# A four-layer kernel whose engines get their pieces of work in another order

### What is the reference?

```
def smooth_quant_linear(x, w):          # int8 linear, scales from column and row maxima
    s = sqrt(max(amax(|x|, axis=0), eps) / max(amax(|w|, axis=0), eps))
    xs, ws = x / s, w * s
    x_q, w_q = round(xs / x_scale), round(ws / w_scale)     # row scales, clipped at 127
    return x_q @ w_q.T * x_scale * w_scale.T

x = x + L0_xattn(layernorm(x), fside, ctx)
#   gate, up = split(smooth_quant_linear(x, fside)); smooth_quant_linear(silu(gate) * up, ctx)
x = x + L0_ffn(layernorm(x), ...)
#   h + sigmoid(h @ router) * (gelu(h @ w1 + b1) @ w2 + b2), over all 512 rows (K = 512)
x = x + L1_xattn(ctx, layernorm(x), ...)
#   in_proj, causal conv of 4 taps, silu -> u; x_proj -> dt, B, C; delta = softplus(...)
#   for 16 states n: state = state * exp(delta * A[:, n]) + delta * u * B[n]; y += state * C[n]
#   (y + D * u) * silu(z)
x = x + L1_ffn(layernorm(x), ...)
#   h = relu(x @ W1 + b1); alpha = softmax(h @ W2 + b2); sum over 8 k of alpha_k * U_k (V_k x)
```

### Which lines change?

Only the lists of POOL, ACT, PE and DVE in ORDER differ; a triple is (stage, first piece, number of pieces). The functions behind the pieces, their waits and the list of the DMA queue are the same. The four PSUM banks of main are given out in the order of PE's list, so that which piece gets which bank follows it.

```diff
-    "pool": pieces(("scan", 53, 8), ("gate_z", 0, 1), ("scan", 61, 3), ("scan_end", 0, 1), ("ln_q", 0, 1), ("soft", 0, 1),
-        ("gate_z", 1, 1), ("smooth1", 0, 1), ("scan_go", 0, 1), ("scan", 0, 1), ("weights", 0, 1), ("ln_x", 0, 1), ("scan", 1, 7),
-        ("smooth2", 0, 1), ("scan", 8, 10), ("ln_f", 0, 1), ("scan", 18, 35)),
+    "pool": pieces(("scan", 53, 6), ("gate_z", 0, 1), ("scan", 59, 4), ("ln_q", 0, 1), ("scan", 63, 1), ("scan_end", 0, 1),
+        ("soft", 0, 1), ("gate_z", 1, 1), ("smooth1", 0, 1), ("scan_go", 0, 1), ("scan", 0, 1), ("weights", 0, 1), ("ln_x", 0, 1),
+        ("scan", 1, 10), ("smooth2", 0, 1), ("scan", 11, 14), ("ln_f", 0, 1), ("scan", 25, 28)),
-    "act": pieces(("gelu1", 0, 2), ("scan", 53, 2), ("gelu1", 2, 2), ("scan", 55, 2), ("gelu1", 4, 2), ("scan", 57, 2),
-        ("gelu1", 6, 1), ("scan", 59, 2), ("gelu1", 7, 1), ("scan", 61, 1), ("ctx_t", 0, 1), ("scan", 62, 1), ("gate_z", 0, 1),
-        ("in_proj", 0, 1), ("conv", 0, 1), ("x_proj", 0, 1), ("dt_proj", 0, 1), ("soft", 0, 1), ("norm_q", 0, 1), ("gate_z", 1, 1),
-        ("scan_go", 0, 1), ("weights", 0, 1), ("scan", 0, 1), ("y_init", 0, 1), ("norm_x", 0, 1), ("xt_x", 0, 1), ("relu", 0, 1),
-        ("scan", 1, 1), ("round1", 0, 1), ("scan", 2, 1), ("relu", 1, 1), ("scan", 3, 1), ("round1", 1, 1), ("scan", 4, 1),
-        ("quant1", 0, 1), ("scan", 5, 1), ("quant1", 1, 1), ("scan", 6, 1), ("quant1", 2, 1), ("scan", 7, 2), ("relu", 2, 1),
-        ("silu", 0, 1), ("relu", 3, 1), ("mix", 0, 1), ("scan", 9, 3), ("vt", 0, 1), ("scan", 12, 1), ("round2", 0, 1),
-        ("scan", 13, 1), ("vt", 1, 1), ("round2", 1, 1), ("quant2", 0, 1), ("scan", 14, 3), ("quant2", 1, 2), ("scan", 17, 2),
-        ("vt", 2, 2), ("scan", 19, 1), ("norm_f", 0, 1), ("scan", 20, 1), ("ln_f", 0, 1), ("scan", 21, 4), ("gelu0", 0, 1),
-        ("scan", 25, 4), ("gelu0", 1, 3), ("scan", 29, 1), ("ln_f", 1, 1), ("scan", 30, 2), ("gelu0", 4, 2), ("scan", 32, 6),
-        ("keep", 0, 1), ("scan", 38, 2), ("gelu0", 6, 1), ("scan", 40, 1), ("gelu0", 7, 1), ("scan", 41, 6), ("scan", 63, 1),
-        ("scan", 47, 6)),
+    "act": pieces(("gelu1", 0, 1), ("scan", 53, 2), ("gelu1", 1, 2), ("scan", 55, 2), ("gelu1", 3, 2), ("scan", 57, 2),
+        ("gelu1", 5, 2), ("scan", 59, 1), ("gelu1", 7, 1), ("scan", 60, 2), ("ctx_t", 0, 1), ("scan", 62, 1), ("gate_z", 0, 1),
+        ("in_proj", 0, 1), ("conv", 0, 1), ("x_proj", 0, 1), ("norm_q", 0, 1), ("dt_proj", 0, 1), ("soft", 0, 1), ("gate_z", 1, 1),
+        ("scan_go", 0, 1), ("weights", 0, 1), ("scan", 0, 2), ("norm_x", 0, 1), ("y_init", 0, 1), ("xt_x", 0, 1), ("round1", 0, 1),
+        ("scan", 2, 1), ("round1", 1, 1), ("scan", 3, 1), ("relu", 0, 1), ("quant1", 0, 1), ("scan", 4, 3), ("quant1", 1, 1),
+        ("relu", 1, 1), ("quant1", 2, 1), ("scan", 7, 3), ("relu", 2, 1), ("silu", 0, 1), ("scan", 10, 1), ("relu", 3, 1),
+        ("scan", 11, 2), ("mix", 0, 1), ("scan", 13, 1), ("vt", 0, 1), ("scan", 63, 1), ("vt", 1, 1), ("scan", 14, 3),
+        ("round2", 0, 2), ("scan", 17, 5), ("quant2", 0, 1), ("scan", 22, 1), ("quant2", 1, 1), ("scan", 23, 1), ("quant2", 2, 1),
+        ("vt", 2, 1), ("scan", 24, 2), ("vt", 3, 1), ("scan", 26, 1), ("norm_f", 0, 1), ("scan", 27, 2), ("ln_f", 0, 1),
+        ("scan", 29, 2), ("gelu0", 0, 1), ("scan", 31, 3), ("gelu0", 1, 2), ("scan", 34, 2), ("ln_f", 1, 1), ("scan", 36, 1),
+        ("gelu0", 3, 2), ("scan", 37, 1), ("gelu0", 5, 1), ("scan", 38, 4), ("gelu0", 6, 1), ("scan", 42, 3), ("gelu0", 7, 1),
+        ("scan", 45, 2), ("keep", 0, 1), ("scan", 47, 6)),
-    "pe": pieces(("up1", 0, 1), ("scan", 0, 1), ("ctx_t", 0, 1), ("up1", 1, 2), ("scan", 53, 4), ("up1", 3, 3), ("scan", 57, 1),
-        ("up1", 6, 1), ("scan", 58, 2), ("up1", 7, 1), ("dn1", 0, 1), ("scan", 60, 2), ("in_proj", 0, 4), ("x_proj", 0, 1),
-        ("dt_proj", 0, 1), ("weights", 0, 1), ("dn1", 1, 3), ("cmax1", 0, 2), ("scan_go", 0, 1), ("y_add", 0, 1), ("smooth1", 0, 1),
-        ("scan", 1, 2), ("xt_x", 0, 1), ("hid", 0, 1), ("weights", 1, 1), ("hid", 1, 1), ("scan", 3, 1), ("weights", 2, 1),
-        ("hid", 2, 1), ("scan", 4, 1), ("quant1", 0, 1), ("scan", 5, 1), ("quant1", 1, 1), ("scan", 6, 1), ("quant1", 2, 1),
-        ("scan", 7, 2), ("gateup", 0, 1), ("hid", 3, 1), ("scan", 9, 1), ("mix", 0, 1), ("scan", 10, 1), ("vx", 0, 1), ("cmax2", 0, 1),
-        ("vx", 1, 1), ("smooth2", 0, 1), ("scan", 11, 1), ("vt", 0, 1), ("vx", 2, 1), ("out", 0, 1), ("vt", 1, 1), ("vx", 3, 1),
-        ("scan", 12, 4), ("quant2", 0, 1), ("scan", 16, 1), ("out", 1, 1), ("quant2", 1, 2), ("scan", 17, 1), ("down", 0, 1),
-        ("scan", 62, 1), ("scan", 18, 1), ("vt", 2, 1), ("scan", 19, 1), ("vt", 3, 1), ("out", 2, 1), ("scan", 20, 1), ("out", 3, 1),
-        ("scan", 21, 2), ("scan", 63, 1), ("ln_f", 0, 1), ("up0", 0, 2), ("scan", 23, 3), ("up0", 2, 1), ("scan", 26, 1),
-        ("ln_f", 1, 1), ("scan", 27, 1), ("up0", 3, 2), ("scan", 28, 3), ("up0", 5, 1), ("scan", 31, 2), ("up0", 6, 1),
-        ("scan", 33, 1), ("dn0", 0, 1), ("scan", 34, 5), ("up0", 7, 1), ("scan", 39, 1), ("dn0", 1, 1), ("scan", 40, 5), ("dn0", 2, 1),
-        ("scan", 45, 4), ("dn0", 3, 1), ("scan", 49, 4)),
+    "pe": pieces(("up1", 0, 1), ("scan", 53, 1), ("up1", 1, 2), ("scan", 54, 1), ("up1", 3, 1), ("scan", 0, 1), ("scan", 55, 2),
+        ("up1", 4, 1), ("ctx_t", 0, 1), ("scan", 57, 1), ("up1", 5, 1), ("scan", 58, 1), ("up1", 6, 1), ("scan", 59, 1), ("up1", 7, 1),
+        ("scan", 60, 1), ("dn1", 0, 1), ("scan", 61, 1), ("in_proj", 0, 4), ("x_proj", 0, 1), ("weights", 0, 1), ("dt_proj", 0, 1),
+        ("dn1", 1, 2), ("weights", 1, 1), ("cmax1", 0, 1), ("dn1", 3, 1), ("weights", 2, 1), ("cmax1", 1, 1), ("scan_go", 0, 1),
+        ("y_add", 0, 1), ("smooth1", 0, 1), ("scan", 1, 1), ("xt_x", 0, 1), ("scan", 2, 2), ("hid", 0, 1), ("quant1", 0, 1),
+        ("hid", 1, 1), ("scan", 4, 2), ("quant1", 1, 1), ("scan", 6, 2), ("quant1", 2, 1), ("scan", 8, 1), ("gateup", 0, 1),
+        ("hid", 2, 1), ("scan", 9, 1), ("hid", 3, 1), ("scan", 10, 3), ("mix", 0, 1), ("vx", 0, 1), ("cmax2", 0, 1), ("vx", 1, 1),
+        ("scan", 13, 2), ("vt", 0, 1), ("scan", 15, 1), ("smooth2", 0, 1), ("vt", 1, 1), ("vx", 2, 1), ("scan", 16, 1), ("vx", 3, 1),
+        ("scan", 17, 1), ("out", 0, 1), ("scan", 18, 1), ("scan", 62, 1), ("scan", 19, 4), ("quant2", 0, 3), ("vt", 2, 2),
+        ("scan", 23, 1), ("down", 0, 1), ("out", 1, 1), ("scan", 24, 4), ("out", 2, 2), ("ln_f", 0, 1), ("scan", 28, 4), ("up0", 0, 2),
+        ("scan", 32, 1), ("up0", 2, 1), ("scan", 33, 2), ("ln_f", 1, 1), ("scan", 35, 1), ("up0", 3, 1), ("scan", 36, 1),
+        ("up0", 4, 3), ("scan", 37, 4), ("dn0", 0, 1), ("scan", 41, 2), ("up0", 7, 1), ("dn0", 1, 1), ("scan", 43, 5), ("scan", 63, 1),
+        ("dn0", 2, 1), ("scan", 48, 2), ("dn0", 3, 1), ("scan", 50, 3)),
-    "dve": pieces(("scan", 53, 3), ("gate_z", 0, 1), ("scan", 56, 7), ("in_proj", 0, 1), ("scan", 63, 1), ("scan_end", 0, 1),
-        ("ctx_max", 0, 1), ("x_proj", 0, 1), ("ln_q", 0, 1), ("weights", 0, 1), ("y_gate", 0, 1), ("soft", 0, 1), ("cmax1", 0, 2),
-        ("route1", 0, 1), ("weights", 1, 1), ("route1", 1, 1), ("gate_z", 1, 1), ("smooth1", 0, 1), ("weights", 2, 1),
-        ("y_gate", 1, 1), ("y_add", 0, 1), ("weights", 3, 3), ("ln_x", 0, 1), ("quant1", 0, 1), ("scan", 0, 1), ("xt_x", 0, 1),
-        ("quant1", 1, 2), ("scan", 1, 2), ("quant1", 3, 1), ("scan", 3, 2), ("quant1", 4, 1), ("scan", 5, 3), ("gateup", 0, 1),
-        ("scan", 8, 2), ("silu", 0, 1), ("mix", 0, 1), ("cmax2", 0, 1), ("mixed", 0, 1), ("smooth2", 0, 1), ("scan", 10, 1),
-        ("mixed", 1, 1), ("quant2", 0, 1), ("scan", 11, 1), ("quant2", 1, 1), ("mixed", 2, 1), ("quant2", 2, 1), ("add", 0, 1),
-        ("scan", 12, 1), ("quant2", 3, 1), ("scan", 13, 2), ("quant2", 4, 1), ("scan", 15, 2), ("mixed", 3, 1), ("scan", 17, 1),
-        ("add", 1, 1), ("down", 0, 1), ("ln_f", 0, 1), ("scan", 18, 3), ("add", 2, 1), ("scan", 21, 1), ("ln_f", 1, 1),
-        ("scan", 22, 3), ("add", 3, 1), ("scan", 25, 24), ("route0", 0, 1), ("scan", 49, 1), ("route0", 1, 1), ("scan", 50, 3)),
+    "dve": pieces(("scan", 53, 3), ("ln_q", 0, 1), ("scan", 56, 3), ("gate_z", 0, 1), ("scan", 59, 4), ("in_proj", 0, 1),
+        ("scan", 63, 1), ("scan_end", 0, 1), ("ctx_max", 0, 1), ("x_proj", 0, 1), ("weights", 0, 1), ("y_gate", 0, 1), ("cmax1", 0, 1),
+        ("soft", 0, 1), ("route1", 0, 1), ("weights", 1, 1), ("cmax1", 1, 1), ("weights", 2, 1), ("route1", 1, 1), ("gate_z", 1, 1),
+        ("weights", 3, 2), ("smooth1", 0, 1), ("y_gate", 1, 1), ("y_add", 0, 1), ("weights", 5, 1), ("scan", 0, 1), ("ln_x", 0, 1),
+        ("quant1", 0, 3), ("xt_x", 0, 1), ("scan", 1, 2), ("quant1", 3, 1), ("scan", 3, 2), ("quant1", 4, 1), ("scan", 5, 3),
+        ("gateup", 0, 1), ("scan", 8, 5), ("silu", 0, 1), ("mix", 0, 1), ("cmax2", 0, 1), ("mixed", 0, 1), ("smooth2", 0, 1),
```

(5 more changed lines are left out.)

### What did one profiled run look like?

One profiled execution on the slowest core, in us unless ns is written; L12 is line 12 of the kernel. 1 busy time (PEld: TensorE's weight loads), 2 busy tenths in 40 slices (PEclk: granted clock), 3 DMA queues, 4 the chain that ended last, 5 costly groups with the idle time before them and its releaser, 6 DMA issues. The chain is left out here.

```text
span 1155.6 us, 12085 instructions
## 1 busy us (share of the span) xinstructions
PE 864.5 (75%) x3980; PEld 502.5 (43%) x3980; DVE 844.3 (73%) x1061; ACT 661.0 (57%) x946; POOL 762.4 (66%) x675
## 2 busy tenths in 40 slices
PE   5531437988876878988867878988867878989497
PEld 2220226555344436455334436454334447455243
DVE  4679897786678797776678897776688897774311
ACT  2629347858636357858636257858736258766120
POOL 0258669998285479997285479997275479997100
PEclk9755657999787898999877898999878998999779
DMA  8302110000000006000100006000100013000000
GB/s 225 144 2 81 65 55 1 1 1 1 4 34 1 1 2 236 1 1 1 36 2 0 1 5 233 1 1 1 37 1 0 1 54 130 1 1 1 0 1 36
DMA packets 25639, 40.29 MB, mean 35 GB/s; under 512 B 7061, under 2 KB 9657, under 8 KB 25066
## 3 DMA queue, kind: packets, MB, share of 16 engines
q1 hardware_dynamic: 25578, 39.54, 10.0%
HBM read 35.34 MB, written 4.19 MB: 34 GB/s over the span
## 5 line engine op out<-in xcount | busy, mean ns | idle before, releaser
L464 POOL TENSOR_TENSOR y<-y,ring 128x512 f32<-128x512 f32 x256 | 330.0, 1290 | 101.5 <-DVE ring L1147 101.4
L1153 DVE TENSOR_TENSOR_SCAN ring<-dA,ring 128x512 f32<-128x512 f32 x256 | 311.4, 1217 | 68.0 <-ACT dA L591 55.9
L439 POOL TENSOR_TENSOR ring<-du,Bs 128x512 f32<-128x512 f32 x256 | 331.8, 1298 | 3.6 <-ACT Bs L586 3.6
L591 ACT ACTIVATE dA<-delta,A_c 128x512 f32<-128x512 f32 x256 | 172.5, 686 | 143.9 <-DVE ring L1153 143.3
L939 PE MATMUL main<-late,fq 128*128 128x512 f32 x512 | 229.1, 604 | 0.0
L755 PE MATMUL main<-hb,w_hl 128*128 128x256 f16 x1536 | 187.2, 284 | 30.6 <-ACT fq L687 24.9
L1147 DVE TENSOR_TENSOR ring<-ring,bcC 128x512 f32<-128x512 f32 x256 | 169.6, 664 | 43.7 <-PE bcC L805 43.7
L755 PEld LDWEIGHTS main<-hb,w_hl 128*128 128x128 f16 x1536 | 154.5, 102 | 63.2 <-ACT fq L687 28.9
L939 PEld LDWEIGHTS main<-late,fq 128*128 128x128 f32 x512 | 99.6, 195 | 116.6 <-issue 114.4
L687 ACT ACTIVATE fq<-main,vecs,down_by 128x256 f32<-128x256 f32 x128 | 63.1, 562 | 5.9 <-PE main L755 5.3
L591 ACT ACT_TABLE_LOAD x44 | 56.5, 1283 | 17.2 <-DVE up_by L1061 16.4
(11 more groups left out here) (221 smaller groups left out, 1244.1 us busy)
## 6 DMA issues: line engine op xcount, KB each, us to landing
late<-in_L_ffn_w_dram SPq DMA_DIRECT2D x5, 4096.0 KB, 13.5
x<-in_x_dram SPq DMA_DIRECT2D x4, 1024.0 KB, 7.1
fq<-in_fside_BxS2xS_dram SPq DMA_DIRECT2D x4, 1024.0 KB, 5.6
out_dram<-x SPq DMA_DIRECT2D x4, 1024.0 KB, 4.7
c_sb<-in_ctx_dram SPq DMA_DIRECT2D x4, 512.0 KB, 5.7
late<-in_L_ffn_V_dram SPq DMA_DIRECT2D x1, 1024.0 KB, 12.0
late<-in_L_ffn_U_dram SPq DMA_DIRECT2D x8, 128.0 KB, 5.5
y<-in_L_ffn_W_dram SPq DMA_DIRECT2D x1, 1024.0 KB, 5.9
```

What stands on the lines that cost most here:

```text
L439: nc.gpsimd.tensor_tensor(ring[:, i % RING, :], du[:, e, :], Bs[:, n % 2, :], ALU.mult).then_inc(sems["dbu"], 1)
L464: nc.gpsimd.tensor_tensor(y[:, e, :], y[:, e, :], ring[:, i % RING, :], ALU.add).then_inc(sems["ysum"], 1)
L591: nc.scalar.activation(dA[:, i % 2, :], delta[:, e, :], ACT.Exp, scale=A_c[:, e, n:n + 1]).then_inc(sems["exp"], 1)
L1153: nc.vector.tensor_tensor_scan(r, dA[:, i % 2, :], r, 0.0, ALU.mult, ALU.add).then_inc(sems["scan"], 1)
```

### How long did it take before?

| what | value |
|---|---|
| median of 3 runs | 1158.04 us |
| profiled execution, its own time | 1157.38 us |
| span of its trace | 1155.6 us |
| mean granted TensorE clock | 0.858 of full speed |
| PE busy | 864.5 us (75%) |
| DVE busy | 844.3 us (73%) |
| POOL busy | 762.4 us (66%) |
| ACT busy | 661.0 us (57%) |
| first scan of batch 0, of batch 1 on DVE | 94.69 us, 348.97 us |

### What was predicted before the run?

Each batch of about 256 us was split between two limits, POOL full in one stretch and DVE in another. 8 + 2 - 2.6 = 7 us, 4 to 5 after PE's stretching, about 17 over four batches: 1141 us, range 1118 to 1168.

### Faster or slower?

Change in run time: -1.8%.

The changed kernel takes 1137.22 us (median of 4 runs, 1134.54 to 1137.48) against 1157.67 us before: ratio 0.9818, 95% interval 0.9801 to 0.9835, so 20.4 us less. The profiled execution took 1137.29 us, its span is 1135.5 us. Ratios compare undisturbed executions: one of the 13 of the kernel before that ran beside the first four experiments took 2912.09 us and is not among them.

A forecast was written before the change was run, and what follows sets the result against it.

The forecast's parts named there:

- POOL's filled wait: Before smooth2's root, where POOL waits 15.7 us: scan slots 10 to 12 fill it, 3 x 2.59 = 7.8 us a batch.
- the four terms of its sum: Per batch: 8 us from POOL's slots, 2 from the head, minus 2.6 for table loads, less PE's stretched chain.
- its later start: Feed-forward part on PE: starting later stretches PE's chain, leaving 4 to 5 of the 7 us a batch.
- the strongest way to the other side: Down seven slots (13 us) later on DVE, PE busy behind it: up0 to dn1 end later, 1173 us; slower 0.25.
- PE's chain would be stretched: Feed-forward part on PE: the later start lowers the gain from 7 us to 4 to 5 us a batch.
- The head: norm_q and half of cmax1 ahead of soft: fills DVE's 4.4 us ACT wait, partly hides xn's 4.9; 2 us net.
- One more change between gelu and exp: On ACT, between gelu0 and exp: two table loads of 1283 ns, 2.6 us a batch, part of it hidden.
- The sum, 17 us: Whole kernel: 4 to 5 us a batch remaining, about 17 us over four batches, giving 1141 us.

The follow-up runs named there:

- the first four experiments: Kernel before with stages from silu three slots later (1216.16 us), feed-forward seven later (1229.54 us), or only the new head (1158.58 us); changed kernel with old head (1141.11 us).

### Why was the prediction right, and which terms were off?

The forecast was 1141 us, in a range of 1118 to 1168 us, with a chance of 0.68 for faster; 1137.2 us were measured, against 1157.7 us before. The side and the size came out, and POOL's filled wait is part of the cause, as forecast. The other part, the closer spacing of the feed-forward pieces, was not in the forecast, and of the four terms of its sum three were off and one was not measured alone.

**The main cause.** The changed order does two things that pay only together. It gives POOL scan slots to do in a stretch where it had waited for DVE, and so leaves fewer slots to the stretch in which POOL's own pace, 2.4 us a slot, moves the work on: 27 slots in 63.6 us instead of 34 in 80.8 us. And it packs the feed-forward pieces into fewer slots, so that PE and ACT keep up. The forecast counted 7.8 us a batch for three slots laid ahead of the attention's second smoothing. POOL's wait there fell from 15.7 to 9.1 us in the batch looked at and from 54.6 to 34.0 us in all. With these three slots laid back behind the smoothing, and the pieces around it moved along, the wait was 61.8 us and the kernel took 1165.5 us, 26 to 28 us more than the changed one, about 7 us a batch. Half of this is something else: in each batch POOL, with its work in arrears, held one small DVE instruction for 3.5 to 3.8 us longer than its 0.17 us, 14.5 us in all, and in the batch looked at DVE was then busy 23.99 of the 24.14 us up to the next layer norm, so the delay went straight on to it. Counted in full, it leaves 3 to 3.5 us a batch for the three slots themselves; this is worked out from the trace, no run took the hold away. The forecast's 7.8 us is above both figures. It priced a slot at 2.59 us, the sum of two mean durations; but POOL's instructions overlap a little, and where POOL is full the slots passed at 2.38 us before and 2.36 us after.

**The feed-forward part on PE.** The forecast saw its later start as a cost that eats 2 to 3 us a batch, and named, as the strongest way to the other side, that it would end later and give 1173 us. In the changed kernel it started 4.7 us later, counted from the start of the quantized attention, and was through earlier: from its layer norm to its second half's first matmul 68.2 us instead of 76.1 us, and from there to its end 79.1 instead of 84.2 us. The step that failed is that PE's chain would be stretched. The new order also packs these pieces into fewer slots, with the last piece of its first half 26 slots behind down on PE rather than 31, and the forecast did not look at that. With the old spacing and all else as changed, the kernel took 1192.6 us, 54 us more, and PE's waits for casts and gelu rose by 59 us. From layer norm to second half that kernel took 17.1 us longer, 11.0 us of it idle time of PE and 6.1 us the same matmuls at a granted clock of 0.90 instead of 1.00. With the order of before and its later stages merely laid three slots, or three and seven, further back, it took 1216.2 and 1229.5 us. So the named rival is real, and would have been far dearer than the 15 us that it was given; the new spacing is what kept it away. Whether the shorter distance does this or the pieces' new places among the casts, which stand at two of every four slots, no run tells apart: the old spacing was only ever moved by three or seven slots, which changes these places. Nor did a run have the new spacing alone in the order of before.

**The head.** Taking the layer norm and half of the column maxima ahead of the softplus was counted as 2 us a batch. With only this part done, the kernel took 1158.6 us against 1157.9 us: nothing (ratio 1.0008, 0.9996 to 1.0021). With only this part undone in the changed kernel it took 1141.1 us: 4 us over four batches, hardly clear of the scatter. Of the two waits of DVE that it was to shorten, the one for the normalized input went (19.5 us in all before), but the one for ACT inside the softplus, which it was to fill, grew from 13.2 to 20.8 us with this part alone, and to 21.6 us in the changed kernel. With this part alone the time from the end of dn1 on PE to the next quantization fell from 16.3 to 14.5 us, and the second half of the feed-forward part, whose pieces were regrouped with the head, took 86.6 instead of 84.2 us.

**One more change between gelu and exp.** It was charged with 2.6 us a batch. The table loads are there: in the changed kernel 48 and 44 instead of 44 and 40, of 1283 ns each, so 10.3 us of ACT.

```profile
L688 ACT ACT_TABLE_LOAD x44 | 56.5, 1283 | 13.4 <-PE main L756 12.8
...
L592 ACT ACT_TABLE_LOAD x48 | 61.6, 1283 | 0.9
```

The Trainium skill, ScalarE: Activation LUTs, section What ACT_TABLE_LOAD costs, gives about 1283 ns for the load itself and a drain of about 1380 ns beside it. The load agrees with this trace, the drain does not show in it: at 93 of the changed kernel's 109 loads ACT stood idle less than 0.1 us before the load and less than 0.1 us behind it. What the loads cost in time was not measured alone. DVE's waits for a decay grew from 55.9 to 70.1 us, but DVE's idle time before its scans only from 68.0 to 71.0 us, as its waits there for POOL went from 11.9 to 0.5 us. Here are the scans before and after:

```profile
L1153 DVE TENSOR_TENSOR_SCAN ring<-dA,ring 128x512 f32<-128x512 f32 x256 | 311.4, 1217 | 68.0 <-ACT dA L591 55.9
```

```profile
L1154 DVE TENSOR_TENSOR_SCAN ring<-dA,ring 128x512 f32<-128x512 f32 x256 | 311.2, 1215 | 71.0 <-ACT dA L592 70.1
```

The sum, 17 us, lay near 20.4 us partly by luck: the three slots and the head were worth less than forecast, and the stretching that was to take some of it back did not occur. The gain is also not the same in each batch: counted from one quantization to the next it was 1.3, 8.6 and 4.4 us, and 5.4 us behind the last, where the forecast had an even 4 to 5 us. In the first batch there is no late work, and the weights are set up.

### What carries over to other kernels?

Where several engines walk fixed lists, look for the engine that is full in one stretch and waits in another, and move its work across, ahead of the piece that it waits for; here laying back three slots of 2.4 us cost 7 us a batch, about half of it through a DVE instruction that was held beside a POOL in arrears. Price a slot by the pace at which slots pass, not by the sum of mean durations. Such a move is only half a change: the pieces behind it in the other engines' lists had to be packed anew, as a piece that needs nobody stands idle behind a cast that waits for a slot, and laying the later stages back without that cost 58 to 72 us. A wait that is filled pays only if it comes last, which one run with that part alone tells. And such a run is to be read for what else it moved, instruction by instruction: the same DVE instructions were 14.5 us longer in one of these.

### What did the runs show of the hardware?

The same addition of two 128x2048 tensors in DVE took 2.45 us in one batch and 4.90 us in another of the same execution, and one of POOL's multiplications 1.27 or 3.32 us, where they lay side by side. In the changed kernel, DVE and POOL at down's last step in the fourth batch, and then in the third:

```profile
932.48 2.45 DVE L1278 TENSOR_TENSOR x<-x,xn 128x2048 f32<-128x2048 f32 x1
```

```profile
932.75 3.32 POOL L440 TENSOR_TENSOR ring<-du,Bs 128x512 f32<-128x512 f32 x1
```

```profile
677.54 4.90 DVE L1278 TENSOR_TENSOR x<-x,xn 128x2048 f32<-128x2048 f32 x1
```

```profile
677.80 1.27 POOL L440 TENSOR_TENSOR ring<-du,Bs 128x512 f32<-128x512 f32 x1
679.02 1.27 POOL L465 TENSOR_TENSOR y<-y,ring 128x512 f32<-128x512 f32 x1
```

In each pair one engine was held and the other ran at its usual pace. The Trainium skill, GPSIMD Engine Reference, section Specifications, says that POOL's SBUF interfaces are shared with VectorE, with contention where DVE reads two SBUF inputs; both pairs agree. Which of the two is held decides 2.4 us on the way to ln_f: of the changed kernel's third batch, 4.7 us slower than its second, 2.4 us lie there.

A longer hold shows with the three slots laid back behind the smoothing, at the instruction on nine columns that makes the scales of the second quantization:

```profile
417.73 3.79 DVE L1231 TENSOR_SCALAR sc<-rm 128x9 f32<-128x9 f32 x1
```

```profile
417.80 1.26 POOL L440 TENSOR_TENSOR ring<-du,Bs 128x512 f32<-128x512 f32 x1
419.01 1.26 POOL L465 TENSOR_TENSOR y<-y,ring 128x512 f32<-128x512 f32 x1
420.23 1.26 POOL L440 TENSOR_TENSOR ring<-du,Bs 128x512 f32<-128x512 f32 x1
```

It ended 0.03 us after the last of three POOL instructions that followed each other without a pause, and it did so in all four batches of this kernel (3.97, 3.79, 3.65 and 3.80 us). In the changed kernel, where it fell into 1.05 us in which POOL was idle, it took its usual time:

```profile
405.50 0.17 DVE L1231 TENSOR_SCALAR sc<-rm 128x9 f32<-128x9 f32 x1
```

So here a hold lasted longer than one instruction of the other engine, and it was a small instruction that paid most.
